# A full output pass beside expert 6, two experts' rows redone by gather and scatter, and other orders in the lead-in and ahead of the last route

### What does this kernel compute?

```python
# x: (2, 2048, 256) f32; DI = 512, 16 states, 8 experts of capacity 640, hidden 1024
def attn(x):                                   # a selective state-space layer
    xn = (x - mean) * rsqrt(var + 1e-5) * norm_w + norm_b
    xi, z = split(xn @ in_proj_w.T)
    xc = silu(causal_conv4(xi) + conv_b)
    xp = xc @ x_proj_w.T
    delta = softplus(xp[..., :1] * dt_w[:, 0] + dt_b)
    h[t] = exp(delta * A) * h[t-1] + delta * B * xc     # 16 states of each channel
    y = sum(h * C) + xc * D_skip
    return x + (y * silu(z)) @ out_proj_w.T

def ffn(x):                                    # top-2 of 8 experts, by capacity
    gates = softmax(x @ router_w + router_b)
    mask = top2(gates), cut to the first 640 tokens of each expert
    h = gelu(buf @ w1 + b1); out = h @ w2 + b2
    return sum over experts of gates * mask * out

x = layernorm(x + attn(x))
x = layernorm(x + ffn(x))
```

### Which lines change?

LATE becomes 6. The output is loaded when experts 0 to 5 have been added, and its statistics, normalisation and stores stand beside expert 6. The rows of expert 6 are added to y_rows, then gathered back (ym), normalised on their own (mo) and scattered over the stored output. The rows of expert 7 are gathered after them and scattered after expert 6's have landed. In every expert the first tile of the second product waits for GELU group by group. In the lead-in the last conv group has two taps on VectorE, the last dx and two of the first uT tiles are made on VectorE, the SiLU table is loaded earlier, normalisations and the last xi copy change places, and TensorE runs more warm-up transposes. Ahead of the last route it runs sixteen more, and one rstd moves behind a copy. Left out below: declarations of the new tiles and semaphores.

```diff
--- before.py
+++ after.py
@@ -47,7 +47,7 @@
 LAG = 6
 HALF_SEC = SEC // 2
 LAST = NSEC - 1
-LATE = EXPERTS - 1
+LATE = EXPERTS - 2
 
 
 
@@ -154,7 +154,7 @@
 
 
 BY_POOL = list(itertools.accumulate(int(pool_makes(n)) for n in range(NSEC * NST)))
-BY_SCALAR = [QT * (n + 1) - made for n, made in enumerate(BY_POOL)]
+BY_SCALAR = [QT * (n + 1) - made - 2 for n, made in enumerate(BY_POOL)]
 
 
 def build(nc, x, norm_w, norm_b, in_w, conv_w, conv_b, xp_w, dt_w, dt_b, a_log, d_skip, out_w,
...
@@ -551,6 +569,7 @@
                 sp.wait_ge(fo_done, FT * (s + 1))
                 sp.dma_start(out_v[s], yo[:, s * FT:(s + 1) * FT]).then_inc(out_stored, 16)
             sp.wait_ge(out_stored, 16 * (NT // FT))
+            sp.wait_ge(mid_out, 16 * ST)
             sp.wait_ge(late_out, 16 * ST)
 
         @block.gpsimd
@@ -665,7 +684,7 @@
             front_shift(0)
             first_rstd(1)
             front_shift(1)
-            for g in range(DG):
+            for g in range(DG - 1):
                 make_dx(0, g)
 
@@ -714,19 +733,15 @@
             pool.dma_start(b2_bc[:, :, :].rearrange("p e d -> p (e d)"),
                            b2.rearrange("e d -> (e d)").partition_broadcast(P)).then_inc(added, 16)
             pool.memset(yg[:, :, :], 0.0).then_inc(yg_zeroed, 1)
-            for e in range(EXPERTS):
-
-                pool.wait_ge(added, 16 * ST * e + 16)
-                pool.sem_inc(landed, 1)
-                pool.wait_ge(gidx_done, e + 1)
-                if e == LATE:
-                    continue
-                for t in range(ST):
-                    pool.wait_ge(eow_done, ST * e + t + 1)
-                    pool.indirect_dma_start(
-                        y_rows[:, :], bass.IndirectOffsetOnAxis(ap=gidx[:, e % 2, t:t + 1], axis=0),
-                        eo_w[:, e % 2, t, :], None, bounds_check=TOK - 1, oob_is_err=False,
-                        compute_op=ALU.add).then_inc(added, 16)
+            pool.memset(ym[:, :, :], 0.0).then_inc(mid_zeroed, 1)
+            pool.memset(mhalf5[:, :], -0.5).then_inc(mid_zeroed, 1)
+
+            def add_rows(e, t):
+                pool.wait_ge(eow_done, ST * e + t + 1)
+                pool.indirect_dma_start(
+                    y_rows[:, :], bass.IndirectOffsetOnAxis(ap=gidx[:, e % 2, t:t + 1], axis=0),
+                    eo_w[:, e % 2, t, :], None, bounds_check=TOK - 1, oob_is_err=False,
+                    compute_op=ALU.add).then_inc(added, 16)
 
             def all_rstd(s):
                 now = slice(s * FT, (s + 1) * FT)
@@ -735,6 +750,14 @@
                 pool.wait_ge(fveps_done, s + 1)
                 pool.tensor_tensor(frstd[:, now], fveps[:, now], mhalf[:, :], ALU.pow).then_inc(frstd_done, 1)
 
+            def gather(e, to, done):
+
+                for t in range(ST):
+                    pool.indirect_dma_start(
+                        to[:, t, :], None, y_rows[:, :],
+                        bass.IndirectOffsetOnAxis(ap=gidx[:, e % 2, t:t + 1], axis=0),
+                        bounds_check=TOK - 1, oob_is_err=False).then_inc(done, 16)
+
             def late_rstd(t):
                 pool.wait_ge(lmv_done, t + 1)
                 pool.tensor_scalar(lveps[:, t:t + 1], lmv[:, t, 1:2], EPS, None, ALU.add).then_inc(lveps_done, 1)
@@ -746,28 +769,52 @@
 
                 pool.wait_ge(lo_done, t + 1)
                 pool.indirect_dma_start(
-                    out[:, :], bass.IndirectOffsetOnAxis(ap=gidx[:, LATE % 2, t:t + 1], axis=0),
+                    out[:, :], bass.IndirectOffsetOnAxis(ap=gidx[:, (LATE + 1) % 2, t:t + 1], axis=0),
                     lo[:, t, :], None, bounds_check=TOK - 1, oob_is_err=False).then_inc(late_out, 16)
 
-            pool.wait_ge(yg_zeroed, 1)
-            for t in range(ST):
-                pool.indirect_dma_start(
-                    yg[:, t, :], None, y_rows[:, :],
-                    bass.IndirectOffsetOnAxis(ap=gidx[:, LATE % 2, t:t + 1], axis=0),
-                    bounds_check=TOK - 1, oob_is_err=False).then_inc(yg_in, 16)
+            for e in range(LATE):
+                pool.wait_ge(added, 16 * ST * e + 16)
+                pool.sem_inc(landed, 1)
+                pool.wait_ge(gidx_done, e + 1)
+                for t in range(ST):
+                    add_rows(e, t)
+
+
+            pool.wait_ge(added, 16 * ST * LATE + 16)
+            pool.sem_inc(landed, 1)
+            pool.wait_ge(gidx_done, LATE + 1)
             for s in range(FT + 2):
                 all_rstd(s)
-            late_rstd(0)
+            for s in yt_in:
+                pool.wait_ge(s, 16)
+            add_rows(LATE, 0)
             all_rstd(6)
-            late_rstd(1)
+            add_rows(LATE, 1)
             all_rstd(7)
-            late_rstd(2)
-            late_rstd(3)
+            for t in range(2, ST):
+                add_rows(LATE, t)
+
+
+            pool.wait_ge(added, 16 * ST * (LATE + 1) + 16)
+            pool.wait_ge(mid_zeroed, 2)
+            gather(LATE, ym, mid_in)
+            pool.wait_ge(yg_zeroed, 1)
+            pool.wait_ge(gidx_done, EXPERTS)
+            gather(LATE + 1, yg, yg_in)
+            pool.wait_ge(mmv_done, ST)
+            pool.tensor_scalar(mveps[:, :], mmv[:, :, 1], EPS, None, ALU.add).then_inc(mveps_done, 1)
+            pool.wait_ge(mveps_done, 1)
+            pool.tensor_tensor(mrstd[:, :], mveps[:, :], mhalf5[:, :], ALU.pow).then_inc(mrstd_done, 1)
             pool.wait_ge(out_stored, 16 * (NT // FT))
-            late_rows(0)
-            late_rows(1)
-            late_rstd(4)
-            for t in range(2, ST):
+            for t in range(ST):
+                pool.wait_ge(mo_done, t + 1)
+                pool.indirect_dma_start(
+                    out[:, :], bass.IndirectOffsetOnAxis(ap=gidx[:, LATE % 2, t:t + 1], axis=0),
+                    mo[:, t, :], None, bounds_check=TOK - 1, oob_is_err=False).then_inc(mid_out, 16)
+            for t in range(ST):
+                late_rstd(t)
+                if t == 0:
+                    pool.wait_ge(mid_out, 16 * ST)
                 late_rows(t)
 
         @block.scalar
@@ -929,12 +976,14 @@
             act.wait_ge(norm_in, 32)
             for k in range(KD):
                 take_xnT(0, k)
+            act.preload_act_table_set("silu_and_others")
             for g in FIRST_GROUPS[:3]:
                 take_xi(0, g)
-            for i in range(QT):
-                normalise(1, i)
+            normalise(1, 0)
+            normalise(1, 1)
             take_xi(0, FIRST_GROUPS[3])
-            act.preload_act_table_set("silu_and_others")
+            normalise(1, 2)
+            normalise(1, 3)
             act.wait_ge(small_in, 16 * 5)
             silu_xc(0)
             act.preload_act_table_set("natural_log_exp_and_others")
@@ -954,7 +1003,7 @@
             act.wait_ge(nega_done, 1)
             exp_decay(0)
             exp_decay(1)
-            for i in range(QT):
+            for i in range(2):
                 make_uT(0, i)
             for k in range(KD):
                 take_xnT(1, k)
@@ -1044,9 +1093,10 @@
             for i in range(QT):
                 act.wait_ge(last_ygT, i + 1)
                 act.activation(ygT[:, i, :], banks[:, 4 + i, :], ACT.Copy).then_inc(last_ygT_taken, 1)
-            for i in range(QT):
+            for i in range(QT - 1):
                 last_rstds(i)
             take_last_x1T(0)
+            last_rstds(QT - 1)
             take_last_x1T(1)
             gate_exps(LAST)
 
@@ -1056,6 +1106,12 @@
             act.wait_ge(xgT_psum, 2)
             act.activation(xgT[:, 0, 1, :], banks[:, 4:6, :].rearrange("p a b -> p (a b)")[:, 0:CAP], ACT.Copy)\
                 .then_inc(xgT_done, 1)
+            def normalise_all(s):
+                act.wait_ge(fnmr_done, s + 1)
+                for n in range(s * FT, (s + 1) * FT):
+                    act.activation(yo[:, n, :], yt[:, n, :], ACT.Identity,
+                                   bias=nmr[:, n:n + 1], scale=frstd[:, n:n + 1]).then_inc(fo_done, 1)
+
             for e in range(EXPERTS):
 
                 act.wait_ge(weights_in, 16 * 4)
@@ -1065,12 +1121,9 @@
                     pair = banks[:, 2 * (m % 2):2 * (m % 2) + 2, 0:HALF]
                     act.activation(hid[:, m, :].rearrange("p (a b) -> p a b", a=2), pair, ACT.Gelu,
                                    bias=b1_sb[:, e, m:m + 1]).then_inc(gelu_done, 1)
-
-            for s in range(NT // FT):
-                act.wait_ge(fnmr_done, s + 1)
-                for n in range(s * FT, (s + 1) * FT):
-                    act.activation(yo[:, n, :], yt[:, n, :], ACT.Identity,
-                                   bias=nmr[:, n:n + 1], scale=frstd[:, n:n + 1]).then_inc(fo_done, 1)
+                if e == LATE:
+                    for s in range(NT // FT):
+                        normalise_all(s)
 
         @block.tensor
         def _(pe):
@@ -1090,6 +1143,8 @@
                 if g == 0:
                     pe.wait_ge(uT_act, BY_SCALAR[n])
```

(107 more changed lines are left out.)

### Where does the old version spend its time?

The page is one execution under the profiler, slowest core; times in us unless marked ns, Lnnn a source line. Parts: engine busy times, 40 slices in busy tenths (PEclk is TensorE's granted clock), DMA queues, the critical chain, the costliest instruction groups (busy, mean ns, idle before and its releaser), DMA issues.

```text
span 1294.8 us, 20372 instructions
## 1 busy us (share of the span) xinstructions
PE 1173.3 (91%) x7486; PEld 1008.2 (78%) x7486; DVE 874.7 (68%) x1252; ACT 936.8 (72%) x1599; POOL 865.1 (67%) x561
## 2 busy tenths in 40 slices
PE   8898898899979889997998999898879999999995
PEld 6777797788769778976987897788668777777774
DVE  4697888879888988987898888898861111111125
ACT  4899999999899989989898988998921111111115
POOL 1497877877897798889779978998953221211245
PEclk9998999899989999999999999898989999999998
DMA  3144120121212122111211201133302322333345
GB/s 87 51 125 131 40 76 33 43 88 44 65 43 91 41 67 82 50 51 43 82 39 67 69 33 37 48 115 111 111 25 82 69 54 85 94 102 102 93 123 199
DMA packets 62082, 96.89 MB, mean 75 GB/s; under 512 B 9591, under 2 KB 47628, under 8 KB 61854
## 3 DMA queue, kind: packets, MB, share of 16 engines
q1 hardware_dynamic: 51406, 79.13, 18.7%
q0 software_dynamic: 10032, 15.13, 5.2%
q10 hardware_dynamic: 544, 1.31, 0.3%
HBM read 73.47 MB, written 27.65 MB: 78 GB/s over the span
## 4 chain that ended last, share of the span: by engine, by line
PE 59%; ACT 19%; DVE 8%; POOL 7%; issue 5%; DMA 2%; POOLq 0%; DVEq 0%; ACTq 0%; SPq 0%
PE banks L1423 11%; PE banks L1412 11%; PE banks L1094 10%; PE banks L1105 8%; DVE h L1438 6%; ACT decay L780 6%; ACT uT L797 5%; PE banks L1138 5%; POOL ch L632 3%; PE banks L1208 3%; PE banks L1152 2%; PE banks L1117 2%; PE banks L1162 2%; POOL slot_rows L661 2%; PE banks L1184 2%
## 5 line engine op out<-in xcount | busy, mean ns | idle before, releaser
L632 POOL TENSOR_TENSOR ch<-h,c_bc 128x1024 f32<-128x1024 f32 x255 | 601.8, 2374 | 111.2 <-DVE h L1438 95.6
L1438 DVE TENSOR_TENSOR_SCAN h<-decay,carry,banks 128x512 f32<-128x512 f32 x384 | 474.3, 1265 | 73.0 <-PE banks L1094 47.8
L1094 PE MATMUL banks<-ident,uT 128*128 128x128 f32 x2048 | 330.4, 286 | 75.2 <-DVE h L1438 31.0
L780 ACT ACTIVATE decay<-delta,nega 128x512 f32<-128x512 f32 x512 | 359.6, 713 | 31.2 <-DVE h L1438 28.8
L1094 PEld LDWEIGHTS banks<-ident,uT 128*128 128x128 f32 x2048 | 249.3, 146 | 137.2 <-DVE h L1438 68.0
L1105 PE MATMUL banks<-ident,ch 128*128 128x128 f32 x2048 | 315.3, 281 | 1.7 <-POOL ch L632 1.6
L1105 PEld LDWEIGHTS banks<-ident,ch 128*128 128x128 f32 x2048 | 250.6, 146 | 2.4 <-POOL ch L632 2.4
L1066 ACT ACTIVATE hid<-banks,b_sb 128x640 f32<-128x640 f32 x64 | 50.8, 794 | 221.0 <-PE banks L1412 221.0
L726 POOL DMA_INDIRECT y_rows<-eo_w,gidx x35 | 54.3, 1550 | 202.2 <-DVE eo_w L1730 196.9
L1438 DVE TENSOR_TENSOR_SCAN h<-decay,banks 128x512 f32<-128x512 f32 x128 | 150.7, 1208 | 35.7 <-PE banks L1094 31.1
L797 ACT ACTIVATE uT<-dxT_odd,bcT 128x512 f32<-128x512 f32 x232 | 158.5, 710 | 0.0
(11 more groups left out here) (183 smaller groups left out, 1528.4 us busy)
## 6 DMA issues: line engine op xcount, KB each, us to landing
c_bc<-c_rows SPq DMA_DIRECT2D x64, 512.0 KB, 3.7
w_even<-in_w_dram SPq DMA_DIRECT2D x8, 1024.0 KB, 6.9
w_odd<-in_w_dram SPq DMA_DIRECT2D x8, 1024.0 KB, 7.5
slot_rows<-rows POOLq DMA_DIRECT2D x1, 5160.0 KB, 25.9
xg<-slot_rows SPq DMA_DIRECT2D x7, 645.0 KB, 4.3
x_in<-in_x_dram SPq DMA_DIRECT2D x8, 512.0 KB, 6.4
xb<-in_x_dram SPq DMA_DIRECT2D x8, 512.0 KB, 7.3
y_rows<-rows SPq DMA_DIRECT2D x8, 512.0 KB, 6.4
```

The source lines that it names most:

```text
L632: pool.tensor_tensor(ch[:, j % RC, :, :], h[:, k % RH:k % RH + 2, :], c_bc[:, q % RB, n % 2:n % 2 + 1, :].to_broadcast([P, 2, SEC]), ALU.m ...
L780: act.activation(decay[:, k % RD, :], delta[:, c % 2, g, :], ACT.Exp, scale=nega[:, n % NST, g:g + 1]).then_inc(decay_done, 1)
L1094: mm = pe.transpose(u_ps[k % 2][:, tcol(i)], uT[:, n % 2, i, g * P:(g + 1) * P], ident[:, :])
L1438: dve.tensor_tensor_scan(h[:, k % RH, :], decay[:, k % RD, :], u_ps[k % 2], start, ALU.mult, ALU.add).then_inc(scans, 1)
```

### How long did it take before?

| | before |
|---|---|
| median of 3 runs | 1294.79 us (1292.49 to 1294.80) |
| the profiled execution's own time | 1296.53 us |
| its span | 1294.8 us |
| TensorE matmul busy | 1173.3 us, 91% |
| VectorE / ScalarE / GpSimd busy | 874.7 / 936.8 / 865.1 us |
| chain that ended last | TensorE 59%, ScalarE 19%, VectorE 8%, GpSimd 7% |
| second product of the experts, idle time ahead | 1.9 us (w_odd) and 1.4 us (w_even), ended by GELU on ScalarE |

### What was predicted before the run?

TensorE was taken to bound the kernel nearly everywhere, GpSimd's chain of small steps the very end. Sum: 1294.8 - 6.5 + 5.5 + 0.5, about 1294; predicted 1294.0 us, range 1288.5 to 1299.

### Faster or slower?

About level: a run takes 0.33% less time than it did.

The changed kernel takes 1290.45 us (median of 20 runs, 1288.27 to 1294.96), beside 1295.22 us for the kernel before (20 runs, 1292.49 to 1296.78). The ratio is 0.9967, with a 95% interval of 0.9961 to 0.9974: faster by 0.33%, about 4.3 us. The profiled execution took 1291.73 us, its span is 1290.0 us.

What follows compares the result with a forecast made beforehand.

Steps and rivals of the forecast that it cites:

- The gain ahead of expert 6: Lead-in, last route and GELU waits together: 3 us earlier plus 3 us, taken as 6.5 us in the sum.
- Lead-in: Before the sections: about 1.5 us from warm-up transposes and about 1 us from moved taps and uT products.
- The warm-up: Ten more warm-up transposes ahead of the lead-in's first projection, at clock 0.81, should give back about 1.5 us.
- Taps and uT tiles: Lead-in: two of twelve tap products leave TensorE, two of four first uT products leave ScalarE; about 1 us.
- Sections: Between lead-in and last route: the prediction named no gain or loss here.
- Ahead of the last route: Just before the last route: half a microsecond saved.
- GELU: In the experts the second product no longer waits for all of GELU; 3.3 us idle shown, 3 us saved.
- The stall in expert 6: Six statistics groups of about 1.9 us delay VectorE taking tile 0; TensorE stalls about 5.5 us.
- the shorter wait: Expert 6: TensorE waits again at tile 4, for less than the 5.5 us stall; no size given.
- ScalarE's output pass: In expert 6: the pass falls into TensorE's stall and costs nothing more.
- The end: After expert 6's adds, GpSimd's gathers, scatters and expert 7's tiles at about 3 us each: 1 us saved to 2 lost.
- The strongest slower way: At the end: middle scatters must land before the first late one, behind VectorE's normalise holding TensorE's banks; 1299 us.

### Why the prediction held, and which of its terms did not

The time forecast was 1294.0 us in a range of 1288.5 to 1299; measured are 1290.45 us. The range held, but it was 5 us wide to either side and took in a miss of about 4 us in the largest term. The forecast gave no change 0.38 and a faster kernel 0.36; the kernel is faster by 0.33% [0.26%, 0.39%].

**Main cause.** What was done ahead of expert 6 gains more than the new tail costs. With the tail of before put back, the rest of the change brings the ratio to the kernel before to 0.9923 [0.9898, 0.9948] (1283.61 us): 10.0 us gained ahead of the tail. With the new tail it is 0.9967: the full output pass beside expert 6 is a loss of about 0.44%, 5.7 us, because expert 6's last add, which everything at the end waits for, comes later behind the output statistics (7.0 us in the traces). What is left are the 4.3 us measured. The lead-in is the largest part of the gain: with the lead-in of before put back, the ratio went to 1.0009 [0.9999, 1.0019], 5.4 us. The second product made to wait for all of GELU again cost 2.7 us, and the kernel without the sixteen warm-up transposes ahead of the last route 1.4 us, within the noise.

**The gain ahead of expert 6** was forecast as 6 us by its terms (the sum took 6.5) and is 10.0 us by the times, 12.3 us between the two traces. This is the step that failed, by the size of its terms; in the traces:

- Lead-in, forecast 2.5 us. At section 0's table load it is 2.3 us, but not by the terms forecast. The warm-up was to give 1.5 us, told as ten transposes; the change adds twenty, ten of them right ahead of the projection. That ran at a granted clock of 0.88 instead of 0.81 (7.83 us in the chain instead of 8.73), but started 0.5 us later behind the ten, so 0.4 us. Taps and uT tiles were to give 1 us and gave 1.9: the two taps fewer 0.9 us (4.33 instead of 5.19), and TensorE's first uT products began 2.2 us earlier (46.54 for 48.75), 1.0 us more than the steps ahead of them. That the sum came out is luck. Against an old lead-in the times say 5.4 us, more than the trace at any point; the runs with the old lead-in were at a lower granted clock (0.962 to 0.968, for a median of 0.970), and at the same clock the difference is about 1.9 us by an estimate from the times and clocks of the runs. How the lead-in acts on the clock of the rest stays open.
- Sections, forecast unchanged. The lead grew from 2.3 to 5.2 us in them, though their instructions are the same. Between 640 and 760 us the granted clock was 0.96 before and 0.99 after. With the old lead-in put back it was 0.99 as well in the one execution profiled, and that execution, with the same instructions as the kernel before up to there, reached the last output projections 3.0 us ahead of it (954.30 for 957.28). So this part may belong to the profiled execution of before and not to the change. The Trainium skill (TensorE: Matmul & The Clock Gate, Part 1) says that the number of slow matmuls at the start differs from run to run of one kernel. That agrees with the runs in so far as their clock differs too: 0.963 to 0.971 over 20 of the changed kernel.
- Ahead of the last route, forecast 0.5 us, seen 3.0 us. Before, the granted clock was 0.66 from 960 to 972 us, and eight route products took 1.85 us; after, 0.95 from 954 to 964 us and 1.03 us. Without the sixteen transposes 1.2 us of the 3.0 were lost; the other 1.8 us are argued to be the moved rstd, which was not run alone.
- GELU, forecast 3 us in all eight experts, seen 4.1 us in the seven up to expert 6's second product, but 2.2 us at the last scatter (2.7 us by the times, 0.9988 [0.9976, 1.0000] with the wait put back). The forecast took the 3.3 us of idle time of the matmul rows; the weight-load rows of the same line, on the page of before, show 3.1 + 2.3 us ended by GELU, of which 4.0 us are in those seven experts:

```profile
L1423 PEld LDWEIGHTS banks<-w_odd,hid 128*128 128x128 f32 x320 | 60.5, 190 | 11.2 <-ACT hid L1066 3.1
L1423 PEld LDWEIGHTS banks<-w_even,hid 128*128 128x128 f32 x320 | 60.5, 190 | 10.4 <-ACT hid L1066 2.3
```

**The stall in expert 6**, forecast at 5.5 us as a term of the sum, from six groups of statistics of 1.9 us: it came where and why it was forecast, but the groups took 1.64 us each (1216.94 to 1226.79) and the idle time was 4.24 us. Then 2.7 us more were lost because the next 48 matmuls took 13.21 us, at a granted clock of 0.81 over 1228 to 1240 us, a mix of the two levels, 1.2 and 2.4 GHz; the forecast had no term for that, and the shorter wait that it expected at tile 4 did not come. With the tiles taken between the statistics there was no stall, and the clock in that stretch was 1.00. The Trainium skill (TensorE: Matmul & The Clock Gate, Part 1) says that activity opens the gate of this clock and that it closes after idle time; by that rule matmuls behind a stall can run slower too, and the trace agrees, though not for every stall: with GELU's wait put back TensorE idled 3.63 us there, and the clock behind it was 1.00. The stall delays expert 6's last add, and with it the end, but not alone: with the tiles taken between the statistics expert 7 began 7.1 us earlier, counted from the start of expert 6's second product, and the time was nearly the same (ratio 0.9956 [0.9943, 0.9968]), since the add came only 1.9 us earlier behind GpSimd's eight rstds. ScalarE's output pass cost nothing, as forecast, but only as long as the stall was there; without it TensorE waited 1.55 us for GELU behind that pass.

**The end**, forecast as 1 us saved to 2 us lost, GpSimd taking about 3 us for each tile of expert 7: it takes 3.27 us, and from expert 6's last add to the end the new tail needs 47.9 us where the old one, put back, needs 47.4. Overlapping the five tiles took 4.2 us out of that chain in the trace, and the kernel came to 0.9952 [0.9935, 0.9968]. So the chain on GpSimd is what the forecast said it is. The stall and the end together, 6 us in the forecast, measure about 5.7 us by the kernel with the old tail: the size was right, but by the traces the loss lies in expert 6's last add, 7.0 us later, and removing the stall alone does not bring it back.

**The strongest slower way**, middle scatters that must land before the first late one, cost next to nothing: GpSimd did wait for them, 1.31 us, but at each of the other four tiles it waits 1.25 us for VectorE's normalise, which ran during the first wait too. VectorE's normalise held TensorE's banks for 2.4 us, but no matmul stands on the chain that ended last from expert 6's last add on, so this cost nothing either.

### What carries over to other kernels?

Moving a pass off the last stage pays only if what replaces it there is shorter on the engine that ends last; here 15.8 us of output pass went, and five more gathers, five more scatters and a serial loop of five tiles came in its place, and from expert 6's last add to the end it is 47.9 us instead of 47.4. The rest of the change without the new tail took 1283.61 us, the fastest kernel measured here. A stall on the chain that ended last is worth only its distance to the next longest path (1.9 us of 7 here), so look at what else the same end waits for before putting a whole stall into a sum. Where one engine makes small steps tile after tile for another, have it make the next tile's step before it waits for this one's: on GpSimd, for expert 7's five tiles, this took 4.2 us out of the trace and about 2 us off the time.

### What was not expected of the hardware?

A stall of TensorE can be paid twice: after 4.24 us idle its next 48 matmuls took 2.7 us longer, at a granted clock of 0.81. In three other executions with the same 4.24 us they took 1.8 to 2.6 us longer, and after 3.63 us idle, with GELU's wait put back, 32 matmuls took 7.17 us at a clock of 1.00, nearly the undisturbed time. The weight-load rows and the matmul rows of one line differ in idle time, 5.4 and 3.3 us in eight experts, 4.0 and 2.4 us in the first seven; the wait, once undone, gave back 4.1 us there, as the weight-load rows say. Twenty more warm-up transposes, ten of them right ahead of the projection, raised its clock from 0.81 to 0.88, but delayed its start by 0.5 us, and 0.4 us were left. The kernels with the old lead-in ran at a lower clock over the whole execution (0.962 to 0.969, for a median of 0.970 in the changed kernel); why is not shown.
